# A hand-written table of steps in a 16-slot pass is reordered, and one VectorE step moves into the scan

## The chip, the cores and the metric

The kernel runs on one core of a Trainium2 chip, everything in float32. The metric is the device time of one execution in microseconds (us); the median of three runs is shown. The profile is of one execution. Its engines are called PE (TensorE, matmuls), DVE (VectorE), ACT (ScalarE), POOL (GpSimd) and SP (SyncE, which here issues transfers). Each runs its own instructions strictly in order and waits on semaphores for the others.

## The reference

Four layers follow one another on x of shape (32, 128, 512) with a context of the same shape: grouped attention, a non-local block, an RWKV block and a cross-attention block with an MLP. The change touches the third. Its core is a recurrence over the 128 tokens for each of 32 heads of 16 channels:

```python
xa = _ln(x, ln1_w, ln1_b)                      # steps x2, stats, whiten, n1
sx = concat([state - xa[:, :1], xa[:, :-1] - xa[:, 1:]])   # shift
xxx = tanh((xa + sx * maa_x) @ maa_w1); xxx = einsum(xxx, maa_w2)   # h, a0, a1, m4
w = exp(-exp(time_decay + tanh(xw @ td_w1) @ td_w2))       # td, w
r, k, v, g = xr @ Wr.T, xk @ Wk.T, xv @ Wv.T, silu(xg @ Wg.T)
def step(s, rkvw):
    a = k_t[..., :, None] * v_t[..., None, :]
    out = einsum('bhi,bhij->bhj', r_t, u * a + s)
    return a + w_t[..., :, None] * s, out
x1 = x + groupnorm(out) * g @ Wo.T                         # gn_*, gate, o0, o1
xc = _ln(x1, ln2_w, ln2_b); rr = sigmoid(xr2 @ Wfr.T); kk = relu(xk2 @ Wfk.T) ** 2
return x1 + rr * (kk @ Wfv.T)                              # fk, fr, fv
```

## The kernel before

The program has three stages, one after another: phase_a (layers one and two), phase_b (layer three) and phase_c (layer four). phase_b handles the 32 batches in 16 groups of two. It does not step through the tokens: the tokens of a batch are paired in blocks of 2, 4, 8, ... 128, and for each block size one set of matmuls (a score) gives what the first half of a block sends to its second. The scan of one group is therefore 16 slots: for batch 0 six scores (block halves h = 2, 4, 8, 16, 32, 64 in slots 0 to 5), PRODUCT in slot 6 (scores by values) and TURNED in slot 7 (a transpose and the add into the output `o`); slots 8 to 15 are the same for batch 1.

A scan is a chain. A score (L1316) fills pS, which is one buffer. DVE copies it out through a mask for h = 2, 4, 8 (`copy_predicated`, L1661), ACT for h = 16, 32, 64 (L1485); POOL meanwhile scales R (`move_r`, L1814) and kT (`move_k`, L1819) for the next score. Only then may the next score run.

To fill the time, each slot's scan work is followed on every engine by steps of other groups, from the table SLOTS_OF. A pass of the loop (one scan, 16 slots) works for four groups at once: letter "p" is the projection for the next group, "l" the late projections of the group being scanned, "f" what follows the scan for the group before, "e" the last steps of the group before that. Passes are numbered from 0 by the group that is scanned. In the first and last passes, where a step has no group, units of phase_c's key and value projections stand in its place.

The table also sets the order of the four PSUM banks in pR. Each step that writes such a bank is an item (function `fills`); items take banks in turn, four in the ring, and an item may start when the item four places before it has been read out by ACT or DVE. The items of a0 and a1 are m0 to m3, four each; `project` on PE takes all four banks ahead of its first matmul:

```python
banks = [fill(pe, R_, pR, i, m, h, moved=[("h", 0)]) for m in MIXES]
```

The steps that matter here, by their lines on PE: fv (L1212, reads s_Wfv), v0x and v0y (L1212, s_Wv; the x half and the y half of one item), u (L1294, L1296), ut (L1302), n1 and gate (L1221), g (L1199), h (L1239, L1244), a0 and a1 (L1255), o0 and o1 (L1212, b_wWo), td (L1279), k (L1199). On DVE: a0 and a1 are eight instructions of L1617, the add of TURNED is L1667, o0 and o1 one of L1707 each. own0 and own1, for batch 0 and 1, make the token's own and its neighbour's part of the output: three DVE instructions (L1640, L1642, L1645). They write `o`, and the add of TURNED comes on top.

Of the kernel before, what the change touches and what calls it, by code (L numbers as in the profile page):

```python
# [14 lines left out]
ALU = mybir.AluOpType  # L15
# [4 lines left out]
P = 128  # L20
# [716 lines left out]
def phase_b(nc, dram, norm, kept):  # L737
# [5 lines left out]
    NH, HD = 32, 16  # L743
# [12 lines left out]

    LAG = {"p": 1, "l": 0, "f": -1, "e": -2}
    SLOTS_OF = [
        [("e", "fv0"), ("p", "x2"), ("l", "v0x")],
        [("e", "fv1"), ("p", "stats")],  # L760
        [("l", "u"), ("l", "v0y"), ("l", "ut")],
        [("p", "whiten"), ("f", "gn_mean"), ("p", "n1"), ("l", "v1"), ("l", "g0x"), ("f", "gn_var"), ("p", "shift")],
        [("f", "gn_div"), ("l", "g0y"), ("l", "g1x"), ("l", "g1y"), ("f", "gate")],
        [("p", "h"), ("l", "own0"), ("p", "a0")],
        [],
        [("p", "a1")],
        [("f", "o0"), ("f", "o1")],
        [("p", "td"), ("p", "sum3"), ("p", "k0x"), ("f", "stats")],
        [("p", "sum2"), ("p", "w"), ("p", "k0y"), ("p", "k1x")],
        [("f", "whiten"), ("p", "k1y"), ("f", "n2")],  # L770
        [("p", "m4"), ("p", "r0"), ("l", "own1")],
        [("f", "shift"), ("p", "r1"), ("p", "first")],
        [("p", "uk"), ("f", "fk0")],
        [("f", "fk1"), ("f", "fr0"), ("f", "fr1")],
    ]

    def fills(kind, step):

        name = {"gate": "gn"}.get(step, step)
        if step[-1] == "x" or step in ("sum3", "sum2", "x2", "stats", "whiten", "shift", "uk", "first", "own0", "own1") or step[:3] == "gn_":  # L780
            return []
        if name[0] == "a":
            return [((m, int(name[1])), "dve") for m in MIXES]
        name = name.rstrip("y")
        who = "dve" if name[0] in "mgo" and name != "gn" or name[:2] == "fv" else "act"
        if name in ("td", "u"):
            return [((name, 0), who)]
        if name in ("n1", "h", "ut", "w", "m4", "gn", "n2"):
            return [((name, h), who) for h in range(2)]
        return [((name[:-1], int(name[-1])), who)]  # L790
# [36 lines left out]
    with ExitStack() as ctx:  # L827
# [22 lines left out]
        x1g, wyg, x2 = kept["x1g"], kept["wyg"], sb("x2", [P, G, D])  # L850
# [8 lines left out]
        v_pad, v_last = (sb(n, [P, G, NH // 2, 3 * HD]) for n in ("v_pad", "v_last"))  # L859
        usum, s0 = sb("usum", [P, G, 2, NH]), pair("s0", [P, KC, G, HD])  # L860
# [330 lines left out]
        def _(pe):  # L1191
# [31 lines left out]
                    mm.then_inc(*ring.filled.up())  # L1223

            def project(i, par, s):
                if s in ("sum3", "sum2", "own0", "own1"):
                    return
                if s == "n1":
                    if not (i + -1).exists():
# [17 lines left out]
                elif s[0] == "a":  # L1247

                    h = int(s[1])
# [287 lines left out]
        def _(dve):  # L1537
# [42 lines left out]
            def project(i, par, s):  # L1580
                if s[-1] == "x" or s in ("sum3", "sum2"):
                    return
                if s == "stats":
                    dve.wait_ge(*x2_ready.all(i))
                    statistics(i, wyg, 0)
                elif s == "whiten":
                    if (i + -1).exists():
                        dve.wait_ge(*R_.full(i + -1, "u", 0))
                    whiten(i, wyg, 0)
                elif s == "shift":  # L1590
                    if (i + -1).exists():
                        dve.wait_ge(*xm_ready.all(i + -1))
                    shift(R_, i, 0)
                    mix(u0, "L2_xattn_maa_x", 0).then_inc(*u0_ready.up())
                elif s == "m4":
                    dve.wait_ge(*R_.full(i, "td", 0))
                    dve.wait_ge(*R_.full(i, "m4", G - 1))
                    first = R_.bank("m4", 0)
                    assert R_.bank("m4", G - 1) == first + G - 1
                    groups = pR[:, first:first + G, :]  # L1600
                    for c in range(KC):
                        ins = nc.vector.scalar_tensor_tensor(out=xm[4][:, c, :].rearrange("p (g t) -> p g t", g=G), in0=groups[:, :, c * T:c * T + T],
                                                             scalar=col("L2_xattn_maa_stack", c, 4),
                                                             in1=sx[0][:, c, :].rearrange("p (g t) -> p g t", g=G), op0=ALU.add, op1=ALU.mult)
                        if c == 1:
                            ins.then_inc(*m4_half.up())
                    ins.then_inc(*R_.emptied["dve"].up(G))
                elif s[0] == "a":
                    h = int(s[1])
                    if h == 0 and (i + -1).exists():  # L1610
                        dve.wait_ge(*R_.full(i + -1, "v", 1))
                        dve.wait_ge(*R_.full(i + -1, "g", 1))
                    for j, name in enumerate(MIXES):
                        bank = take(dve, R_, pR, i, name, h)
                        for m in range(2):
                            c = 2 * h + m
                            ins = nc.vector.scalar_tensor_tensor(out=xm[j][:, c, :], in0=bank[:, m * TOK:m * TOK + TOK],  # L1617
                                                                 scalar=col("L2_xattn_maa_stack", c, j), in1=sx[0][:, c, :], op0=ALU.add, op1=ALU.mult)
                        ins.then_inc(*R_.emptied["dve"].up())
                elif s[0] == "g":  # L1620
                    h = int(s[1])
                    bank = take(dve, R_, pR, i, "g", h)
                    dve.wait_ge(*tanh_g(i, h + 1))

                    gate = gT[par][:, 2 * h:2 * h + 2, :].rearrange("p m n -> p (m n)")
                    nc.vector.scalar_tensor_tensor(out=gate, in0=gate, scalar=1.0, in1=bank, op0=ALU.add, op1=ALU.mult).then_inc(*R_.emptied["dve"].up())
                elif s[:3] == "own":
                    g = int(s[3])

                    def of_heads(tile):  # L1630
                        return tile[:, g, :, :].rearrange("p n (z j) -> p n z j", j=HD)[:, :, 0:3:2, :]

                    def sums(which):
                        return usum[:, g, which, :].rearrange("p (n e) -> p n e", e=2).unsqueeze(3).to_broadcast([P, NH // 2, 2, HD])

                    if (i + -1).exists():
                        dve.wait_ge(*R_.full(i + -1, "gn", 1))
                    dve.wait_ge(*R_.out(i, max("ut", "v", key=lambda name: R_.at[(name, 1)]), 1))
                    own = o[:, g, :].rearrange("p (n e j) -> p n e j", e=2, j=HD)
                    nc.vector.tensor_tensor(own, of_heads(v_pad), sums(0), ALU.mult).then_inc(*own_ready.up())  # L1640
                    dve.wait_ge(*v_moved[g](i, 16))
                    nc.vector.tensor_tensor(of_heads(v_last), of_heads(v_last), sums(1), ALU.mult).then_inc(*last_ready.up())  # L1642
                    dve.wait_ge(*own_ready(i, g + 1))
                    dve.wait_ge(*last_ready(i, 2 * g + 1))
                    nc.vector.tensor_tensor(own, own, of_heads(v_last), ALU.add).then_inc(*last_ready.up())  # L1645
                elif s == "uk":
                    dve.wait_ge(*R_.out(i, "r", 1))
                    odd, even = (tile[:, :, :].rearrange("p c (n two) -> p c n two", two=2) for tile in (rT, kT[par]))
                    nc.vector.tensor_tensor(rk1[:, :, :], odd[:, :, :, 1], even[:, :, :, 0], ALU.mult)
                    for c in range(KC):  # L1650
                        ins = nc.vector.scalar_tensor_tensor(out=ruk[:, c, :], in0=rT[:, c, :], scalar=col("L2_xattn_u", c), in1=kT[par][:, c, :],
                                                             op0=ALU.mult, op1=ALU.mult)
                    ins.then_inc(*ruk_ready.up())

            def scan(i, par, n):
                g, k = divmod(n, SLOTS)
                if k in SCORES and SCORED[k] < RECT:
# [706 lines left out]
```

## Time and profile before

| what | value |
|---|---|
| median of 3 runs | 4189.55 us (4188.99 to 4189.92) |
| the profiled execution, its span | 4189.92 us, 4187.9 us |
| mean granted TensorE clock | 0.981 of full speed |
| PE busy | 3971.5 us, 95% |
| DVE, ACT, POOL busy | 54%, 36%, 34% |
| phase_b's scans | about 1149 to 2685 us |

Busy is the time in which an engine runs an instruction. A wait is an engine's idle time ahead of an instruction; the trace names the instruction of another engine that ended it. The granted clock is what the chip allows TensorE: 1.00 is 2.4 GHz, 0.5 is 1.2 GHz.

### The profile page before, as it was taken

The page shows a single profiled execution, that of the slowest core. Times are in us where ns is not written, and L with a number is a line of the kernel's source. Part 1 is how long each engine was busy: PE and PEld are TensorE (multiplying, and loading weights), DVE is VectorE, ACT ScalarE, POOL GpSimd, SP SyncE. Part 2 cuts the span into 40 slices and gives each one's busy share as a digit, 9 for nine tenths or more (in the row PEclk, how much of TensorE's full clock was granted, in tenths as well). Part 3 has the DMA queues.
Part 4 walks back from the last instruction along what each step waited for, and adds up shares of the span by engine and source line. Part 5 has one row for each costly group of instructions (what it writes and reads, how often), then busy time and mean ns, then how long its engine had stood idle before and what let it go on. Part 6 is the DMA issues. An engine that isn't in the chain of part 4 may idle for free. (4 is left out here: it accounts for less than half of the span.)

```text
span 4187.9 us, 78498 instructions
## 1 busy us (share of the span) xinstructions
PE 3971.5 (95%) x30176; PEld 2492.2 (60%) x30176; DVE 2254.8 (54%) x2705; ACT 1503.1 (36%) x2622; POOL 1405.5 (34%) x1178
## 2 busy tenths in 40 slices
PE   6999999997999999999999999978999999999998
PEld 5666666664666666666666667644544544545443
DVE  3666666664267777766777774325433434434430
ACT  2555555554234434444344433212222322312220
POOL 2333333342254555554554553103121211211210
PEclk8999999998999999999999999988999999999999
DMA  3221222211411001000110002132011010110100
GB/s 102 77 82 65 70 79 79 67 65 66 138 70 51 31 31 41 31 31 31 34 45 33 31 31 83 71 109 109 1 42 37 5 41 3 39 42 1 42 10 10
DMA packets 123637, 212.18 MB, mean 51 GB/s; under 512 B 19296, under 2 KB 39776, under 8 KB 121760
## 3 DMA queue, kind: packets, MB, share of 16 engines
q1 hardware_dynamic: 120736, 200.80, 13.9%
q8 instruction: 279, 4.57, 0.4%
q10 hardware_dynamic: 2560, 6.29, 0.4%
q14 instruction: 62, 0.51, 0.0%
HBM read 125.24 MB, written 67.11 MB: 46 GB/s over the span
## 5 line engine op out<-in xcount | busy, mean ns | idle before, releaser
L2118 PE MATMUL c_pR<-c_proj_w,c_fcT 128*128 128x512 f32 x1024 | 460.0, 597 | 7.2 <-PEq L1965 3.2
L2058 PE MATMUL c_pR<-s_Wfr,c_fc_w 128*128 128x512 f32 x1024 | 458.8, 598 | 5.7 <-ACTq L1965 1.9
L1661 DVE COPY_PREDICATED b_A<-b_mask,b_pS 128x2048 f32<-128x2048 uint32 x96 | 304.4, 3171 | 184.7 <-PE b_pS L1316 183.7
L718 POOL TENSOR_TENSOR a_S<-a_S,a_negmax 128x2048 f32<-128x2048 f32 x64 | 230.9, 3608 | 489.9 <-DVE a_negmax L652 489.9
L1814 POOL TENSOR_TENSOR b_R<-b_R,b_Wh 128x512 f32<-128x512 f32 x192 | 220.1, 1146 | 503.8 <-PE b_pS L1316 503.8
L2058 PEld LDWEIGHTS c_pR<-s_Wfr,c_fc_w 128*128 128x128 f32 x1024 | 191.9, 191 | 246.1 <-issue 241.4
L2118 PEld LDWEIGHTS c_pR<-c_proj_w,c_fcT 128*128 128x128 f32 x1024 | 189.2, 190 | 235.3 <-issue 224.1
L2128 ACT ACTIVATE c_fcT<-c_pR,s_vec 128x512 f32<-128x512 f32 x128 | 88.0, 688 | 609.7 <-PE c_pR L2058 580.9
L2229 DVE TENSOR_TENSOR c_res<-c_res,c_pR 128x512 f32<-128x512 f32 x128 | 88.0, 688 | 399.8 <-PE c_pR L2118 374.9
L2255 POOL TENSOR_TENSOR c_S<-c_S,c_negmax 128x1024 f32<-128x1024 f32 x64 | 121.3, 1895 | 524.3 <-DVE c_negmax L2201 524.3
L1316 PE MATMUL b_pS<-b_R,b_kT 32*128 32x128 f32 x6144 | 228.2, 285 | 42.1 <-POOL b_kT L1819 27.6
L1316 PEld LDWEIGHTS b_pS<-b_R,b_kT 32*128 32x128 f32 x6144 | 191.2, 187 | 127.0 <-issue 76.6
L1772 POOL TENSOR_TENSOR b_xm<-b_xm,b_xT 128x512 f32<-128x512 f32 x160 | 195.1, 1242 | 96.5 <-DVE b_xm L1617 73.8
L648 DVE SCALAR_TENSOR_TENSOR a_S<-a_pS,a_mask 128x2048 f32<-128x2048 f32 x64 | 146.3, 2285 | 144.3 <-PE a_pS L433 144.2
L1485 ACT ACTIVATE b_A<-b_pS 16x512 f32<-16x512 f32 (+2 forms) x224 | 199.8, 892 | 50.5 <-PE b_pS L1316 48.9
L566 ACT ACTIVATE a_probsT<-a_pR 128x512 f32<-128x512 f32 x256 | 138.1, 600 | 201.9 <-PE a_pR L442 201.5
L2209 DVE RECIPROCAL c_rec<-c_pR 128x256 f32<-128x256 f32 x64 | 112.4, 1757 | 158.2 <-PE c_pR L2103 153.9
L668 DVE RECIPROCAL a_rec<-a_pR 128x256 f32<-128x256 f32 x64 | 112.5, 1757 | 121.3 <-PE a_pR L457 116.4
L2240 POOL TENSOR_TENSOR c_rstd<-c_veps,c_half 128x1 f32<-128x1 f32 x64 | 41.0, 641 | 378.5 <-DVE c_veps L2168 378.5
L442 PEld LDWEIGHTS a_pR<-a_ident,a_S 128*128 128x128 f32 x1024 | 116.1, 144 | 58.5 <-issue 57.8
L652 DVE TENSOR_REDUCE a_negmax<-a_S 128x16 f32<-128x2048 f32 x64 | 146.3, 2286 | 2.2
L442 PE MATMUL a_pR<-a_ident,a_S 128*128 128x128 f32 x1024 | 137.0, 280 | 5.4 <-ACT a_probsT L566 3.0
(262 smaller groups left out, 7843.7 us busy)
## 6 DMA issues: line engine op xcount, KB each, us to landing
a_c<-ctx SPq DMA_DIRECT2D x16, 512.0 KB, 4.0
a_x<-x SPq DMA_DIRECT2D x16, 512.0 KB, 5.0
a_kexp<-a_kT SPq DMA_DIRECT2D x512, 16.0 KB, 1.8
mid_cT<-a_cT SPq DMA_DIRECT2D x16, 512.0 KB, 2.6
a_xl<-x SPq DMA_DIRECT2D x32, 256.0 KB, 2.7
a_cl<-ctx SPq DMA_DIRECT2D x32, 256.0 KB, 3.1
mid_x<-a_xl SPq DMA_DIRECT2D x32, 256.0 KB, 3.0
mid_wy<-a_wy SPq DMA_DIRECT2D x32, 256.0 KB, 2.1
```

The lines of the kernel that those rows point to most:

```text
L442: mm = nc.tensor.transpose(bank[:, i * T:i * T + T], S[n % 2][:, 8 * (s[1] == "b") + 4 * b + i, :], ident[:, :])
L566: nc.scalar.activation(probsT[n % 2][:, at:at + 4, :], bank.rearrange("p (h t) -> p h t", h=4), ACT.Exp).then_inc(*emptied["act"].up())
L648: nc.vector.scalar_tensor_tensor(out=S[n % 2][:, :, :], in0=pS[:, :, :].rearrange("p r (h t) -> p (r h) t", t=T), scalar=float(HD) ** -0.5 ...
L652: nc.vector.tensor_reduce(negmax[n % 2][:, :], S[n % 2][:, :, :], AX.X, ALU.max, negate=True).then_inc(*max_found.up())
L718: nc.gpsimd.tensor_tensor(S[n % 2][:, :, :], S[n % 2][:, :, :], negmax[n % 2][:, :].unsqueeze(2).to_broadcast([P, RH, T]), ALU.add)\
L1316: mm = nc.tensor.matmul(pS[:, r, c * P:c * P + P].rearrange("p (e n h) -> p e n h", e=2, h=h), kT[par][at, c, g * T:g * T + T], later, sta ...
L1485: ins = nc.scalar.activation(A[rows, :, 2 * h * b + h:2 * h * b + 2 * h], pS[rows, :, :].rearrange("p r (q t) -> p (r q) t", t=T // 2)[:, ...
L1661: nc.vector.copy_predicated(A[:, :, :].rearrange("p q (n two h) -> p q n two h", two=2, h=h)[:, :, :, 1, :], masks[h][:, :].bitcast(U32).r ...
L1772: nc.gpsimd.tensor_tensor(part, part, xT[0][:, 2 * h:2 * h + 2, :, 1:T + 1].rearrange("p k g t -> p (k g) t"), ALU.add)\
L1814: nc.gpsimd.tensor_tensor(later, later, decay, ALU.mult).then_inc(*r_moved.up())
L2058: mm = nc.tensor.matmul(bank, w[:, c, at * P:at * P + P], src[:, c, :], start=(c == 0), stop=(c == KC - 1))
L2118: mm = nc.tensor.matmul(bank, fcT[part % 2][:, m, g * T:g * T + T], proj_w[:, KC * part + m, :], start=(m == 0), stop=(m == KC - 1))
```

## The change

The rows of the table are written in another order: v0x from slot 0 to 1; whiten (p) from 3 to 2; gn_var to slot 4; gate from 4 to 5, behind h; a0 from 5 to 6, behind PRODUCT; o0 from 8 to 7, ahead of a1; td and sum3 from 9 to 8; k0y to 9; sum2 to 11; shift (f) to 14; fr0 from 15 to 14. The steps own0 and own1 are no longer in the table (before, slots 5 and 12): their three instructions now stand in TURNED itself (slots 7 and 15), in DVE's `scan`, directly ahead of its add.

```diff
     SLOTS_OF = [
-        [("e", "fv0"), ("p", "x2"), ("l", "v0x")],
...
-        [("p", "h"), ("l", "own0"), ("p", "a0")],
...
+        [("e", "fv0"), ("p", "x2")],
...
+        [("f", "o0"), ("p", "a1")],
...
     ]
...
                 elif k == TURNED:
+                    if g == 0:
+                        if (i + -1).exists():
+                            dve.wait_ge(*R_.full(i + -1, "gn", 1))
+                        dve.wait_ge(*R_.out(i, "ut", 1))
...
+                    own = o[:, g, :].rearrange("p (n e j) -> p n e j", e=2, j=HD)
+                    nc.vector.tensor_tensor(own, of_heads(v_pad), sums(0), ALU.mult).then_inc(*own_ready.up())
+                    dve.wait_ge(*v_moved[g](i, 16))
+                    nc.vector.tensor_tensor(of_heads(v_last), of_heads(v_last), sums(1), ALU.mult).then_inc(*last_ready.up())
+                    dve.wait_ge(*own_ready(i, g + 1))
+                    dve.wait_ge(*last_ready(i, 2 * g + 1))
+                    nc.vector.tensor_tensor(own, own, of_heads(v_last), ALU.add).then_inc(*last_ready.up())
                     dve.wait_ge(*last_ready(i, 2 * g + 2))
                     dve.wait_ge(*S_.full(i, "s", g, k))
                     nc.vector.tensor_tensor(o[:, g, :], o[:, g, :], pS[:, 1, :], ALU.add).then_inc(*S_.emptied["dve"].up())
```

The order of pass 1 shows the places. PE, slots 0 to 2, before (L1316 is a score; L1374 a unit that stands in for fv0 and fv1; L1212 is v0x, two halves of its four):

```order
L1316 MATMUL b_pS<-b_R,b_kT 128x128 x16
L1374 MATMUL b_pR<-s_Wfr,s_Wfv 128x512 x4
L1212 MATMUL b_pR<-s_Wv,b_xm 128x512 x2
L1316 MATMUL b_pS<-b_R,b_kT 128x128 x16
L1374 MATMUL b_pR<-s_Wfr,s_Wfv 128x512 x4
L1316 MATMUL b_pS<-b_R,b_kT 128x128 x16
```

and after:

```order
L1316 MATMUL b_pS<-b_R,b_kT 128x128 x16
L1374 MATMUL b_pR<-s_Wfr,s_Wfv 128x512 x4
L1316 MATMUL b_pS<-b_R,b_kT 128x128 x16
L1374 MATMUL b_pR<-s_Wfr,s_Wfv 128x512 x4
L1212 MATMUL b_pR<-s_Wv,b_xm 128x512 x2
L1316 MATMUL b_pS<-b_R,b_kT 128x128 x16
```

The L1212 row has gone from between the first two scores to between the second and the third.

PE, slots 5 to 9, before (L1239 and L1244 are h, L1255 is a0 and then a1, L1324 and L1329 PRODUCT, L1333 TURNED, L1212 o0 and o1, L1279 td):

```order
L1316 MATMUL b_pS<-b_R,b_kT 128x128 x16
L1239 MATMUL b_pR<-b_xn,b_w 128x256 x4
L1244 MATMUL b_pR<-b_xn,b_w 32x128 x8
L1255 MATMUL b_pR<-b_hid,b_w2a 128x256 x8
L1324 MATMUL b_pS<-b_R,b_s_wide 128x128 x4
L1329 MATMUL b_pS<-b_A,b_v_pad 32x128 x32
L1333 MATMUL b_pS<-s_ident,b_oT 128x128 x4
L1255 MATMUL b_pR<-b_hid,b_w2a 128x256 x8
L1316 MATMUL b_pS<-b_R,b_kT 128x128 x16
L1212 MATMUL b_pR<-b_wWo,b_z 128x512 x8
L1316 MATMUL b_pS<-b_R,b_kT 128x128 x16
L1279 MATMUL b_pR<-b_xm,b_td 64x128 x8
```

and after:

```order
L1244 MATMUL b_pR<-b_xn,b_w 32x128 x8
L1221 MATMUL b_pR<-s_ident,b_o 128x128 x8
L1324 MATMUL b_pS<-b_R,b_s_wide 128x128 x4
L1329 MATMUL b_pS<-b_A,b_v_pad 32x128 x32
L1255 MATMUL b_pR<-b_hid,b_w2a 128x256 x8
L1333 MATMUL b_pS<-s_ident,b_oT 128x128 x4
L1212 MATMUL b_pR<-b_wWo,b_z 128x512 x4
L1255 MATMUL b_pR<-b_hid,b_w2a 128x256 x8
L1316 MATMUL b_pS<-b_R,b_kT 128x128 x16
L1212 MATMUL b_pR<-b_wWo,b_z 128x512 x4
L1279 MATMUL b_pR<-b_xm,b_td 64x128 x8
L1316 MATMUL b_pS<-b_R,b_kT 128x128 x16
```

The transpose of `o` (gate, L1221) stands behind h, a0 behind PRODUCT, and o0 between TURNED and a1; one half of the L1212 work and td are left between the scores of slots 8 and 9.

DVE, slots 5 to 9, before (L1617 is a0 and a1, L1661 a score's copy, L1707 the adds of o0 and o1):

```order
L1700 SCALAR_TENSOR_TENSOR b_z<-b_z,b_gT 128x512 x2
L1640 TENSOR_TENSOR b_o<-b_v_pad,b_usum 128x512
L1642 TENSOR_TENSOR b_v_last<-b_v_last,b_usum 128x16x2x16
L1645 TENSOR_TENSOR b_o<-b_o,b_v_last 128x512
L1617 SCALAR_TENSOR_TENSOR b_xm<-b_pR,s_vec,b_sx 128x256 x8
L1667 TENSOR_TENSOR b_o<-b_o,b_pS 128x512
L1617 SCALAR_TENSOR_TENSOR b_xm<-b_pR,s_vec,b_sx 128x256 x8
L1661 COPY_PREDICATED b_A<-b_mask,b_pS 128x1024x2
L1707 TENSOR_TENSOR b_x<-b_x,b_pR 128x512 x2
L1661 COPY_PREDICATED b_A<-b_mask,b_pS 128x512x4
```

and after (the lines are numbered anew: own0 is L1657, L1659, L1662, the add of TURNED L1665, that of o0 L1705, the copy L1642):

```order
L1698 SCALAR_TENSOR_TENSOR b_z<-b_z,b_gT 128x512 x2
L1617 SCALAR_TENSOR_TENSOR b_xm<-b_pR,s_vec,b_sx 128x256 x8
L1657 TENSOR_TENSOR b_o<-b_v_pad,b_usum 128x512
L1659 TENSOR_TENSOR b_v_last<-b_v_last,b_usum 128x16x2x16
L1662 TENSOR_TENSOR b_o<-b_o,b_v_last 128x512
L1665 TENSOR_TENSOR b_o<-b_o,b_pS 128x512
L1705 TENSOR_TENSOR b_x<-b_x,b_pR 128x512
L1617 SCALAR_TENSOR_TENSOR b_xm<-b_pR,s_vec,b_sx 128x256 x8
L1642 COPY_PREDICATED b_A<-b_mask,b_pS 128x1024x2
L1705 TENSOR_TENSOR b_x<-b_x,b_pR 128x512
L1642 COPY_PREDICATED b_A<-b_mask,b_pS 128x512x4
```

Own0 has gone from ahead of a0's eight instructions to behind them, and two adds now stand between it and a1's eight.

## Rows read from the trace of the kernel before

**Rows 1.** The profile's first line, and PE's busy time, share and instructions.

```profile
span 4187.9 us, 78498 instructions
...
PE 3971.5 (95%) x30176; PEld 2492.2 (60%) x30176; DVE 2254.8 (54%) x2705; ACT 1503.1 (36%) x2622; POOL 1405.5 (34%) x1178
```

**Rows 2.** Stretches: length, busy per engine, granted clock, DMA: passes 2-13, 7, 8.

```profile
1325.80:2459.70 1133.90, 1086.71 (x10489) 766.09 (x10488) 812.95 (x1044) 481.29 (x840) 596.74 (x600) 0.99 0.10 34
1796.14:1889.96 93.82, 89.86 (x875) 63.19 (x874) 67.83 (x87) 40.08 (x70) 49.93 (x50) 1.00 0.10 35
1889.96:1985.12 95.16, 91.23 (x875) 64.77 (x875) 67.04 (x87) 40.07 (x70) 49.46 (x50) 0.98 0.10 34
...
1907.10:1910.60 3.50, 3.50 (x40) 3.28 (x41) 3.01 (x4) 1.62 (x3) 1.44 (x1) 0.55 0.96 321
```

**Rows 3.** PE's waits in passes 2 to 13: total us, times, longest.

```profile
PE b_pS L1316 <- POOL b_kT L1819: 22.1, 12, 1.9
PE b_pS L1316 <- POOL b_R L1814: 9.8, 12, 0.8
PE b_pS L1333 <- ACT b_oT L1490: 8.6, 12, 0.7
PE b_pR L1255 <- ACT b_hid L1413: 4.5, 12, 0.4
```

**Rows 4.** PE in pass 7: start, length, line, operands, [idle before <- who ended it].

```profile
1797.27 3.70 PE L1212 MATMUL b_pR<-s_Wfv,b_xT 128*128 128x512 f32 x8
1800.81 1.88 PE L1212 MATMUL b_pR<-s_Wv,b_xm 128*128 128x512 f32 x4
...
1813.29 1.17 PE L1316 MATMUL b_pS<-b_R,b_kT 32*128 32x128 f32 x32 [1.84 <-POOL b_kT L1819]
...
1837.48 0.66 PE L1333 MATMUL b_pS<-s_ident,b_oT 128*128 128x128 f32 x4 [0.72 <-ACT b_oT L1490]
1838.31 1.15 PE L1255 MATMUL b_pR<-b_hid,b_w2a 32*128 32x256 f32 x16 [0.18 <-issue]
1840.27 1.19 PE L1316 MATMUL b_pS<-b_R,b_kT 32*128 32x128 f32 x32 [0.81 <-POOL b_R L1814]
1841.39 7.13 PE L1212 MATMUL b_pR<-b_wWo,b_z 128*128 128x512 f32 x16
1848.46 1.17 PE L1316 MATMUL b_pS<-b_R,b_kT 32*128 32x128 f32 x32
1849.56 1.09 PE L1279 MATMUL b_pR<-b_xm,b_td 128*64 128x128 f32 x16
```

**Rows 5.** DVE in pass 7, slots 0 and 5 to 8, the same columns.

```profile
1797.52 4.78 DVE L1661 COPY_PREDICATED b_A<-b_mask,b_pS 128x2048 f32<-128x2048 uint32 x1 [10.84 <-PE b_pS L1316]
...
1831.13 1.76 DVE L1640 TENSOR_TENSOR b_o<-b_v_pad,b_usum 128x512 f32<-128x512 f32 x1
1832.82 0.68 DVE L1642 TENSOR_TENSOR b_v_last<-b_v_last,b_usum 128x512 f32<-128x512 f32 x1
1833.53 0.69 DVE L1645 TENSOR_TENSOR b_o<-b_o,b_v_last 128x512 f32<-128x512 f32 x1
1834.14 3.22 DVE L1617 SCALAR_TENSOR_TENSOR b_xm<-b_pR,s_vec,b_sx 128x256 f32<-128x256 f32 x8
...
1839.45 3.23 DVE L1617 SCALAR_TENSOR_TENSOR b_xm<-b_pR,s_vec,b_sx 128x256 f32<-128x256 f32 x8 [0.59 <-PE b_pR L1255]
1842.59 4.74 DVE L1661 COPY_PREDICATED b_A<-b_mask,b_pS 128x2048 f32<-128x2048 uint32 x1
1847.11 0.74 DVE L1707 TENSOR_TENSOR b_x<-b_x,b_pR 128x512 f32<-128x512 f32 x1
```

**Rows 6.** PE ahead of the first scan: a1 directly behind a0.

```profile
1101.59 1.82 PE L1255 MATMUL b_pR<-b_hid,b_w2a 32*128 32x256 f32 x16 [3.47 <-DVE b_xm L1617]
```

**Rows 7.** DVE in pass 7, slot 12: own1's second instruction.

```profile
1866.99 1.66 DVE L1642 TENSOR_TENSOR b_v_last<-b_v_last,b_usum 128x512 f32<-128x512 f32 x1
```

**Rows 8.** The copy's line in pass 15: ns shortest/median/longest, starts.

```profile
L1661 DVE COPY_PREDICATED b_A<-b_mask,b_pS x6: 2371/2377/4753, 2556.6 to 2645.3; 128x2048 f32<-128x2048 uint32 x6
```

More of the change, by code:

```diff
@@ L758, in phase_b @@
     SLOTS_OF = [
-        [("e", "fv0"), ("p", "x2"), ("l", "v0x")],
[L760 to L763, printed above, removed]
-        [("p", "h"), ("l", "own0"), ("p", "a0")],
[L765 to L774, printed above, removed]
[16 rows of a table added]
     ]
@@ L779, in fills @@
         name = {"gate": "gn"}.get(step, step)
-        if step[-1] == "x" or step in ("sum3", "sum2", "x2", "stats", "whiten", "shift", "uk", "first", "own0", "own1") or step[:3] == "gn_":
+        if step[-1] == "x" or step in ("sum3", "sum2", "x2", "stats", "whiten", "shift", "uk", "first") or step[:3] == "gn_":
             return []
@@ L1225, in project @@
             def project(i, par, s):
-                if s in ("sum3", "sum2", "own0", "own1"):
+                if s in ("sum3", "sum2"):
                     return
@@ L1626, in project @@
                     nc.vector.scalar_tensor_tensor(out=gate, in0=gate, scalar=1.0, in1=bank, op0=ALU.add, op1=ALU.mult).then_inc(*R_.emptied["dve"].up())
[L1627 to L1645, printed above, removed]
                 elif s == "uk":
@@ L1664, in scan, with of_heads, sums @@
                 elif k == TURNED:
+                    if g == 0:
+                        if (i + -1).exists():
+                            dve.wait_ge(*R_.full(i + -1, "gn", 1))
+                        dve.wait_ge(*R_.out(i, "ut", 1))
+                    def of_heads(tile):
+                        return tile[:, g, :, :].rearrange("p n (z j) -> p n z j", j=HD)[:, :, 0:3:2, :]
+                    def sums(which):
+                        return usum[:, g, which, :].rearrange("p (n e) -> p n e", e=2).unsqueeze(3).to_broadcast([P, NH // 2, 2, HD])
+                    own = o[:, g, :].rearrange("p (n e j) -> p n e j", e=2, j=HD)
[5 more added lines that the diff above has]
+                    nc.vector.tensor_tensor(own, own, of_heads(v_last), ALU.add).then_inc(*last_ready.up())
                     dve.wait_ge(*last_ready(i, 2 * g + 2))
```

14 rows, old and new, of the table SLOTS_OF are left out of this document.

## The prediction

> **What bounds the kernel now.** I read the page's first line and busy shares first: one core, span 4187.9 us inside an execution of 4189.92, and TensorE (PE) busy 95% of it [rows 1]. The changed steps all lie in the second stage, so I then took the stretch of its twelve regular passes (1325.8 to 2459.7 us). PE is busy 1086.71 of 1133.90 us there [rows 2]. PE works in program order, so a pass lasts as long as its matmuls plus the waits in front of them. The list of PE's waits gives 22.1, 9.8, 8.6 and 4.5 us over twelve passes [rows 3]; with a small one of about 0.17 a pass that is 3.92 us a pass: 1.84 ahead of the score of slot 3 (POOL is late), 0.37 ahead of a0 (its input comes from ACT), 0.72 ahead of TURNED of slot 7, 0.18 ahead of a1, 0.81 ahead of the score of slot 8 [rows 3, 4]. Everything else on PE is back to back. So this is a sum of waits: those that go against those that come. The matmuls are the same in number and shape, and DVE, ACT and POOL do the same work, with slack overall.
>
> One more thing is seen there. A pass lasts 93.82 us or 95.16 with equal waits; the longer one holds 3.5 us at a granted clock of 0.55, so nearly all of it at 1.2 GHz in place of 2.4, right behind the 1.84 us wait [rows 2]. 1133.90 less twelve times 93.82 is 8.1, so six of the twelve have such a fall, at 1.34 us each; pass 1 has one too. Seven make 9.4 us.
>
> **The change, part by part.** I call the step that follows a slot's scan work by its name in the table.
>
> *v0x leaves slot 0 for slot 1.* The score of slot 1 may not start before DVE has copied the score of slot 0 out of its only PSUM buffer. PE finished slot 0's score at 1797.3, the copy ran from 1797.52 for 4.78, to 1802.30 [rows 5]. PE fills that with fv0 (to 1800.97) and v0x (to 1802.69) [rows 4]: covered by 0.3 us. Without v0x, PE is there at 1800.97 and waits until 1802.30 plus a handover of 0.15 to 0.2 (PE's end to the copy's start took 0.2): **+1.5 us**, call it wait A. It stands in all 16 passes.
>
> The same 1.8 us of v0x now stand between scores 1 and 2, ahead of the wait of 1.84 [rows 4]. What ends that wait is POOL, which stands behind DVE's statistics of the norm, and these behind fv1; none of it depends on v0x. So PE comes 1.81 later to the same release: **-1.84**, and about 0.05 is left.
>
> *Gate, h and a0.* h now stands before gate, and a0 behind PRODUCT. hid is long there by then: **-0.37**. a0 takes about what a1 does, 1.15 us; its matmuls lie between PRODUCT and TURNED and hide ACT's 0.72 [rows 4]: **-0.72**, and a1's **-0.18** goes as well.
>
> *own0 goes behind a0 on DVE, and o0 goes ahead of a1 on PE.* This is the costly part. The ring of four PSUM banks follows the table. Before, a1's four banks were those of a0, and own0 ran ahead of a0, while PE was busy with h and a0. Now the items read a0 (m0 to m3), o0, a1 (m0 to m3), so m3 of a1 takes the bank of o0, and the code takes all four banks before the first matmul of a1. DVE's order is: 8 instructions of a0, three of own0, the add of TURNED, the add of o0. From the end of a0's matmuls: the eight take 3.2 (3.22 from 1834.14, and 3.23 from 1839.45, where a1's matmuls end [rows 4, 5]); the first pass of the stage shows PE itself waiting 3.47 us for exactly these eight [rows 6]. Own0's three are 1831.13 to 1834.22, 3.09 us, of which the first took 1.76 where the others took 0.68 and 0.69 [rows 5]; own1's second took 1.66 [rows 7]. Uncrowded that is 2.05, crowded 3.1 to 3.5. POOL works during the new place (a move of R, the state, two sums), so I take 3.2. Two adds at about 0.7 each, less overlaps, 1.3; handover 0.15. Sum 3.2 + 3.2 + 1.3 + 0.15 = 7.85. PE has TURNED 0.66 and o0 (half of the 7.13 of o0 and o1) [rows 4], 4.15 with overlaps. Wait B is 7.85 - 4.15: **+3.7 us**. Ends: 2.6 with uncrowded own0, 4.1 with every one of its three held up some more.
>
> The Trainium skill, page "SBUF — State Buffer", section "Who interferes with whom", says that a VectorE instruction with both inputs in SBUF and a GpSimd one that reads SBUF shut each other out, the first one holding the port to its end. The trace agrees: the same multiplication took 0.68 and 1.76 us. By that rule own0 would lie at the crowded end in its new place, and B nearer 3.9; were the rule void, 2.6.
>
> *Only o1 and td are left between the scores of slots 8 and 9.* The first copy of group 1 is again the long one, 4.74 us, and on DVE it stands behind a1's eight instructions: a1 began at 1838.31, the copy ended at 1847.33, 9.02 later [rows 4, 5]. PE had o0 and o1, 7.13, in between, and 0.81 of waiting, so it came at 1848.46 and waited for nothing. Now from a1's start PE has 1.15 + 1.17 + 3.57 + 1.09, less 0.2 of overlap, 6.8; the release comes at 9.02 + 0.15. Wait C: **+2.4 us**. The **0.81** of slot 8 goes, since B gives POOL time. C could be 2.0 at the least, if a1's first bank is ready early.
>
> *The rest.* The fr0, k0y, whiten, n2, sum2 and shift moves leave PE's neighbours with work: own1 (about 3.4 us of DVE) fits between uk and the add of TURNED, which nobody needs before the next pass; fr0 and fk1 change places with fr1 behind both. I count 0 for them; the cover is the 7 us of fk1 and fr1.
>
> **The sum.** A pass: 1.5 + 3.7 + 2.4 - 3.9 = +3.7 us. a0 and a1 exist in scan passes 0 to 14: 15 x 3.7 = 55.5. Pass 15 has A alone, +1.5. In the pass before the first scan, a unit of other work now stands between a0 and a1 and takes the place of the 3.47 wait: -3.5. That is +53.5. The clock: seven falls behind the 1.84 wait go, -9.4. Behind the new waits there is no row; the nearest is that 1.84 us of waiting brought a fall in about half of the passes. B is twice as long, so I let it fall in each, but B's fall slows mostly a1 and a score under DVE's 3.2 us and costs about 0.7; C's falls in half of the passes cost 1.34: 15 x (0.7 + 0.67) = 20. Net +10.5. Ends: -9.4 (never), and +31 (both waits, or C and A, in each pass at full price, 40 less 9.4). So 4189.9 + 53.5 + 10.5 = 4254 for the profiled execution, which stood 0.4 above the median shown: I say 4252.
>
> The Trainium skill, page "TensorE: Matmul & The Clock Gate", section "HAM oscillation — how this bites in real kernels", says that a loop whose pauses let the clock fall pays for it in every iteration. The trace agrees by half: six of twelve passes paid 1.34 us. By that rule B and C would each be paid for in every pass, which is the second rival below.
>
> **The rivals.**
> 1. The waits are smaller: own0 runs uncrowded (B 2.6, -16) and the clock does not fall (-9.4 in place of +10.5). 4189.9 + 53.5 - 16 - 9.4 = 4218. For it: own0's second and third took 0.68 and 0.69. Against: POOL has four operations in that place. Chance 0.17 (up to 4235).
> 2. The clock falls in every pass at full price, and own0 is held up three times (B 4.1, +6): 4189.9 + 53.5 + 6 + 31 = 4280. For it: three waits within 45 us of each pass instead of one. Against: falls behind B lie under DVE's work. Chance 0.13.
> 3. Not slower: the two long copies (4.78, 4.74) are long only because POOL works beside them, and in the new order they take 2.4 like the other four. Then A is nothing and C is 2.4 - 2.4 = 0; a pass is 3.7 - 3.9 = -0.2, 15 of them -3, with -3.5 and -9.4: 4174. It decides from the point at which the first copy takes under about 3.5. Against: in pass 15, where POOL has none of the sums of a0, a1 and m4, the longest of the six copies still took 4.753 us at a median of 2.377 [rows 8]. Chance 0.04.
> 4. The reordering gives back what it costs: B is covered because DVE gets to o0's bank before PE does, and only A and C stand against 3.9. That is 0.0 a pass, or 4180 to 4195 with the edges. It needs a ring order other than the one in the code. Chance 0.05, of which 0.03 falls within 0.2%.
>
> **How the numbers follow.** The forecast, 4235 to 4270, has 0.60. Below it 0.17, above 0.13, the two on the other side 0.09, rest unknown. The range 4214 to 4284 leaves out rivals 3 and 4 and a little at either end. Within 0.2% (8.4 us), about what a measurement here can tell from no change, 0.04; faster 0.06; slower 0.90.
>
> **What would show it.** In the changed kernel's list of PE's waits: the score line waiting for the DVE copy, about 1.5 (16 times) and 2.4 us (15 times), a1's line waiting for DVE (the o0 add) 3.7 us, and none for POOL's 1.84. Passes of about 97.5 us at full clock and 98 to 100 with falls. Own0's three instructions on DVE between a0's eight and the add of TURNED, 2.1 or 3.2 us together. The forecast is wrong if a1 waits under 2 us, if the copy behind slot 0's score is short, or if the last third of a pass, slots 10 to 15, shows a wait that I put at 0.

## The result, and the profile after

The changed kernel takes 4258.03 us (median of 4 runs, 4250.38 to 4264.97) where the kernel before took 4189.74 (the three runs of the table above and one more); the ratio is 1.0165, with a 95% interval of 1.0149 to 1.0181. It is slower by 1.65%. The profiled execution took 4252.37 us, 62.5 more than that of before.

PE's line of the profile, which answers to [rows 1]:

```profile
span 4250.3 us, 78494 instructions
PE 3984.5 (94%) x30176; PEld 2504.9 (59%) x30176; DVE 2213.1 (52%) x2705; ACT 1505.8 (35%) x2622; POOL 1416.7 (33%) x1178
```

The same number of matmuls, busy for 13 us more, and DVE busy for 42 us less, so more work on DVE is not the cause. The stretches, as in [rows 2]: passes 2 to 13, then passes 7 and 9, and 6.8 us at the low clock in pass 7, which begin 1.5 us before a1's wait ends (length, busy time per engine, granted clock, DMA):

```profile
1328.10:2515.98 1187.88, 1101.73 (x10489) 776.82 (x10488) 780.35 (x1044) 483.64 (x840) 605.11 (x600) 0.97 0.10 32
1823.26:1922.49 99.23, 92.07 (x875) 64.96 (x875) 64.91 (x87) 40.31 (x70) 50.51 (x50) 0.97 0.09 33
2021.73:2120.02 98.29, 91.14 (x875) 64.02 (x874) 65.01 (x87) 40.30 (x70) 50.30 (x50) 0.98 0.10 33
1870.20:1877.00 6.80, 5.34 (x50) 4.04 (x51) 4.52 (x11) 0.00 (x0) 2.28 (x3) 0.50 0.00 0
```

The twelve passes take 1187.88 us in place of 1133.90 [rows 2]: 54.0 more, 4.5 a pass. PE's waits in them, as in [rows 3]:

```profile
PE b_pR L1255 <- DVE b_x L1705: 47.2, 12, 3.9
PE b_pS L1316 <- DVE b_A L1642: 30.6, 24, 1.6
PE b_pR L1212 <- DVE b_xm L1617: 4.3, 12, 0.4
PE b_pS L1316 <- ACT b_A L1485: 2.3, 12, 0.2
PE b_pS L1316 <- POOL b_kT L1817: 0.6, 4, 0.2
```

They sum to 85.0 us in place of about 47 [rows 3]: 38 of the 54 are waits. The other 16 are matmuls at the lower clock. Of the rows of before only the one for POOL's kT is left, with 0.6 us in place of 22.1; a1 (L1255) now waits for the add of o0, and the scores for the copies of slots 0 and 8. Pass 7 on PE, as in [rows 4] (start, length, instruction, wait before it and who ended it):

```profile
1829.64 1.17 PE L1316 MATMUL b_pS<-b_R,b_kT 32*128 32x128 f32 x32 [1.56 <-DVE b_A L1642]
...
1840.34 1.17 PE L1316 MATMUL b_pS<-b_R,b_kT 32*128 32x128 f32 x32 [0.15 <-POOL b_kT L1817]
...
1861.93 1.15 PE L1255 MATMUL b_pR<-b_hid,b_w2a 32*128 32x256 f32 x16
1863.01 0.66 PE L1333 MATMUL b_pS<-s_ident,b_oT 128*128 128x128 f32 x4
1864.03 3.70 PE L1212 MATMUL b_pR<-b_wWo,b_z 128*128 128x512 f32 x8 [0.36 <-DVE b_xm L1617]
1871.66 2.09 PE L1255 MATMUL b_pR<-b_hid,b_w2a 32*128 32x256 f32 x16 [3.93 <-DVE b_x L1705]
1873.53 1.93 PE L1316 MATMUL b_pS<-b_R,b_kT 32*128 32x128 f32 x32
1875.38 4.51 PE L1212 MATMUL b_pR<-b_wWo,b_z 128*128 128x512 f32 x8
1879.82 1.09 PE L1279 MATMUL b_pR<-b_xm,b_td 128*64 128x128 f32 x16
1881.88 1.17 PE L1316 MATMUL b_pS<-b_R,b_kT 32*128 32x128 f32 x32 [0.96 <-DVE b_A L1642]
```

Read it as a chain: a0 ends at 1863.08, o0 at 1867.73, and PE then stands until 1871.66. Behind that, a1 takes 2.09 us where it took 1.15, and the score 1.93 where it took 1.17: the clock is down. It fell at about 1870.2, some 2.5 us into the wait, and came back at 1877.0. DVE in the same place, as in [rows 5]:

```profile
1863.10 3.23 DVE L1617 SCALAR_TENSOR_TENSOR b_xm<-b_pR,s_vec,b_sx 128x256 f32<-128x256 f32 x8 [1.62 <-PE b_pR L1255]
1866.24 0.78 DVE L1657 TENSOR_TENSOR b_o<-b_v_pad,b_usum 128x512 f32<-128x512 f32 x1
1866.95 1.66 DVE L1659 TENSOR_TENSOR b_v_last<-b_v_last,b_usum 128x512 f32<-128x512 f32 x1
1868.65 1.55 DVE L1662 TENSOR_TENSOR b_o<-b_o,b_v_last 128x512 f32<-128x512 f32 x1
1870.32 0.69 DVE L1665 TENSOR_TENSOR b_o<-b_o,b_pS 128x512 f32<-128x512 f32 x1
1870.92 0.68 DVE L1705 TENSOR_TENSOR b_x<-b_x,b_pR 128x512 f32<-128x512 f32 x1
1873.77 3.23 DVE L1617 SCALAR_TENSOR_TENSOR b_xm<-b_pR,s_vec,b_sx 128x256 f32<-128x256 f32 x8 [2.16 <-PE b_pR L1255]
1876.91 4.75 DVE L1642 COPY_PREDICATED b_A<-b_mask,b_pS 128x2048 f32<-128x2048 uint32 x1
```

Own0 takes 1866.24 to 1870.20, 3.96 us, with POOL's two sums of a0 beside it:

```profile
1866.43 3.21 POOL L1770 TENSOR_TENSOR b_xm<-b_xm,b_xT 128x512 f32<-128x512 f32 x2
```

Three questions were left for experiments. Is it own0's place, o0's place, or both together that make the wait of a1? Why is own0 twice as long there? And is anything of the loss elsewhere in the table? Each kernel below was timed beside runs of the kernel before on the same chip; those runs had medians of 4182 to 4185 us there, so the ratio is what is to be compared.

### The profile page after: what moved, and what is told of

Read it like the earlier page. It is cut to its first block and busy times, and to the rows that moved or that the text cites. A ratio compares the mean times of both kernels' runs of the same rounds, so it can differ in the third digit from the quotient of the medians.

```text
span 4250.3 us, 78494 instructions
## 1 busy us (share of the span) xinstructions
PE 3984.5 (94%) x30176; PEld 2504.9 (59%) x30176; DVE 2213.1 (52%) x2705; ACT 1505.8 (35%) x2622; POOL 1416.7 (33%) x1178
## 5 line engine op out<-in xcount | busy, mean ns | idle before, releaser
L1642 DVE COPY_PREDICATED b_A<-b_mask,b_pS 128x2048 f32<-128x2048 uint32 x96 | 304.5, 3172 | 155.3 <-PE b_pS L1316 154.8
L1316 PEld LDWEIGHTS b_pS<-b_R,b_kT 32*128 32x128 f32 x6144 | 203.6, 196 | 128.8 <-issue 105.9
L1316 PE MATMUL b_pS<-b_R,b_kT 32*128 32x128 f32 x6144 | 236.7, 292 | 45.3 <-DVE b_A L1642 38.2
L1770 POOL TENSOR_TENSOR b_xm<-b_xm,b_xT 128x512 f32<-128x512 f32 x160 | 212.4, 1350 | 124.0 <-DVE b_xm L1617 106.9
```

Source lines behind the costliest of these rows:

```text
L1316: mm = nc.tensor.matmul(pS[:, r, c * P:c * P + P].rearrange("p (e n h) -> p e n h", e=2, h=h), kT[par][at, c, g * T:g * T + T], later, sta ...
L1642: nc.vector.copy_predicated(A[:, :, :].rearrange("p q (n two h) -> p q n two h", two=2, h=h)[:, :, :, 1, :], masks[h][:, :].bitcast(U32).r ...
L1770: nc.gpsimd.tensor_tensor(part, part, xT[0][:, 2 * h:2 * h + 2, :, 1:T + 1].rearrange("p k g t -> p (k g) t"), ALU.add)\
```

## The experiments

### own0 and own1 in TURNED, the rest of the table as before

```diff
-        [("p", "h"), ("l", "own0"), ("p", "a0")],
+        [("p", "h"), ("p", "a0")],
...
-        [("p", "m4"), ("p", "r0"), ("l", "own1")],
+        [("p", "m4"), ("p", "r0")],
```

with the changed kernel's code of TURNED.

> The table of before, and only own0 and own1 moved into TURNED, ahead of its add. Theory (the waits of PE are what changed, and own0 costs only where it delays the release of a buffer): the scores' buffer is released later, since DVE does a0's eight (3.2 us), own0 (about 4.1 us when crowded, as in the changed kernel) and the add (0.65) from the end of a0; that is 8.1 us after it, where the score of slot 8 started 6.5 us after it before. So the wait ahead of the score of slot 8 grows from 0.81 to about 2.4 us, a1 does not wait longer, and the other waits stay: +1.6 us a pass, 4189.7 + 24 = about 4214, up to 4235 if the clock falls more often. Rival 1 (the table alone is to blame): 4190. Rival 2 (own0's place is the whole loss): 4258.

Measured: ratio 1.0012 (1.0003 to 1.0022), so 5 us and not 24. The wait ahead of the score of slot 8 went from 0.81 to 0.92 only. DVE in pass 7 of this kernel shows why:

```profile
1840.10 0.69 DVE L1657 TENSOR_TENSOR b_o<-b_v_pad,b_usum 128x512 f32<-128x512 f32 x1
1840.71 0.68 DVE L1659 TENSOR_TENSOR b_v_last<-b_v_last,b_usum 128x512 f32<-128x512 f32 x1
1841.42 0.69 DVE L1662 TENSOR_TENSOR b_o<-b_o,b_v_last 128x512 f32<-128x512 f32 x1
1842.23 0.69 DVE L1665 TENSOR_TENSOR b_o<-b_o,b_pS 128x512 f32<-128x512 f32 x1
```

Here own0 takes 2.0 us, since POOL's sums of a0 end at 1840.24 and it next starts at 1841.87. The move of own0 alone is nearly free; my number had carried over the crowded time of another order. The 5 us (the interval allows 1 to 9) are more than the 1.6 us that 0.11 a pass make. In the profiled execution eight of the twelve regular passes had a fall of the clock where the one of before had six; whether that is the rest was not tested. Rival 2 (own0's place is the whole loss) falls. Rival 1 (the table alone) is what the next experiment tests.

### The changed kernel with own0 ahead of a0

```diff
-        [("p", "a0")],
+        [("l", "own0"), ("p", "a0")],
...
-        [("p", "m4"), ("p", "r0")],
+        [("p", "m4"), ("p", "r0"), ("l", "own1")],
```

with own0 and own1 as steps, as in the code of before.

> The changed kernel with own0 ahead of a0 again (slot 6) and own1 behind r0 (slot 12). Theory: own0 then runs partly during PRODUCT and a0's matmuls, but pushes a0's eight back by 1.5 to 2.5 us; o0 then waits for a0's first bank about 2 us in place of 0.36 and a1 for o0's bank 0.2 to 1.2 in place of 3.93: 1.2 to 2.2 us saved, partly given back by the wait ahead of the score of slot 9 (1.0 grows towards 2.4). Passes of 96.5 to 98, in all about 4236 (4222 to 4248). Rival (own0 is all of the new wait): a1 and o0 wait for nothing, 4195. Rival (own0's place does not matter): 4258.

Measured: ratio 1.0059 (1.0042 to 1.0076), some 25 us above before where I expected about 46, and 32 at the least. PE's waits in its middle 1000 us (about ten and a half passes):

```profile
PE b_pS L1316 <- DVE b_A L1661: 41.7, 21, 2.5
PE b_pR L1255 <- DVE b_x L1707: 8.3, 10, 0.9
PE b_pR L1212 <- DVE b_xm L1617: 5.9, 10, 0.6
```

a1 waits 0.8 in place of 3.93, o0 0.6 in place of 0.36 (I had expected 2), and the score of slot 9 waits 2.46 in place of 0.96. Own0 runs uncrowded there, 1847.43 to 1849.44 in one pass, and so pushes a0's eight back by little, which is what I had wrong. With that the passes are 95.5 us at the full clock; only the first few show falls of the clock. So own0's place in this table is worth 1.65% less 0.59%, two thirds of the loss, although it cost 0.12% in the table of before: it costs that much only together with the new order of the other steps. And the wait for the copy of slot 9 that the prediction had put at 2.4 is there when the clock stays up.

### The changed kernel with o0 back in slot 8

```diff
-        [("f", "o0"), ("p", "a1")],
-        [("f", "o1"), ("p", "td"), ("p", "sum3")],
+        [("p", "a1")],
+        [("f", "o0"), ("f", "o1"), ("p", "td"), ("p", "sum3")],
```

> The changed kernel with o0 back in slot 8, ahead of o1, so that a1's banks are those of a0 again; own0 stays behind a0. Theory (DVE's row of work between a0 and the copy is the bound, not the bank of o0 as such): a1 waits about 2.7 us for a0's eight, and the score of slot 8 about 3.4 us for own0 and the add; the score of slot 9 does not wait. 6.2 us of waits there, against 4.3 and 1.0 plus a long fall of the clock now: passes of 98 to 100, in all 4245 to 4275, about 4260. Rival (the bank of o0 makes the wait): the 3.93 goes with nothing in its place, 4200.

Measured: ratio 1.0202 (1.0185 to 1.0219): the slowest of all. PE in one of its passes:

```profile
1878.86 1.15 PE L1255 MATMUL b_pR<-b_hid,b_w2a 32*128 32x256 f32 x16 [2.71 <-DVE b_xm L1617]
1883.73 2.09 PE L1316 MATMUL b_pS<-b_R,b_kT 32*128 32x128 f32 x32 [3.72 <-DVE b_o L1665]
1885.75 9.36 PE L1212 MATMUL b_pR<-b_wWo,b_z 128*128 128x512 f32 x16
```

The bank of o0 no longer takes part, and a1 waits 2.71 for a0's eight, the score 3.72 for own0 and the add. Expected were 2.7 and 3.4. The 7.1 us of o0 and o1 took 9.36 at the low clock. So the ring bank is only where the wait shows; the bound is DVE's row of work between a0 and the next buffer that PE wants, and what PE has to do meanwhile. The run also says that own0 is dear here without o0's new place. What is left different in these slots from the first experiment, where own0 was cheap, is above all a0 in slot 6, behind PRODUCT, in place of slot 5; no run moves a0 alone.

### The changed kernel with v0x back in slot 0

```diff
-        [("e", "fv0"), ("p", "x2")],
-        [("e", "fv1"), ("p", "stats"), ("l", "v0x")],
+        [("e", "fv0"), ("p", "x2"), ("l", "v0x")],
+        [("e", "fv1"), ("p", "stats")],
```

> The changed kernel with v0x back in slot 0. Theory: the wait of 1.55 us ahead of the score of slot 1 goes and that of 1.84 us ahead of the score of slot 3 comes back, so the passes stay as they are within 0.3 us: 4258 (4252 to 4268, the upper part if the clock falls behind the 1.84 as it did before). Rival (the wait of slot 1 is a loss of its own): 16 x 1.55 less, 4233.

Measured: ratio 1.0164 (1.0141 to 1.0186), the same as the changed kernel. The 1.55 went and the 1.84 came back, in every pass. The rival (a loss of 25 us of its own) falls.

### Only v0x moved, in the table of before

```diff
-        [("e", "fv0"), ("p", "x2"), ("l", "v0x")],
-        [("e", "fv1"), ("p", "stats")],
+        [("e", "fv0"), ("p", "x2")],
+        [("e", "fv1"), ("p", "stats"), ("l", "v0x")],
```

> The table of before with only v0x moved from slot 0 to slot 1. Theory: the wait of 1.84 ahead of the score of slot 3 is exchanged for 1.55 ahead of the score of slot 1 and 0.15 left of the other; a pass is 0.1 to 0.2 us shorter, and the falls of the clock behind the 1.84 either go (up to 1.3 us a pass less) or turn up behind the 1.55: 0 to -15 us against before. Rival (the new wait adds to the old): +25 us.

Measured: ratio 0.9995 (0.9986 to 1.0005), no change that can be told. Regular passes of the profiled execution took 93.7 to 93.8 us each, without the falls of before. That execution, at 4173.55 us, was the fastest of the ten, and the median of the ten is that of before.

### Only slots 8 to 15 reordered

The table of before with the moves of td, sum3, k0y, sum2, shift, fr0 and the whiten of letter f (slot 11 to 10, which the list of moves above leaves out).

```diff
-        [("p", "td"), ("p", "sum3"), ("p", "k0x"), ("f", "stats")],
-        [("p", "sum2"), ("p", "w"), ("p", "k0y"), ("p", "k1x")],
-        [("f", "whiten"), ("p", "k1y"), ("f", "n2")],
...
+        [("f", "stats"), ("p", "k0x"), ("p", "k0y")],
+        [("f", "whiten"), ("p", "w"), ("p", "k1x")],
+        [("p", "k1y"), ("p", "sum2"), ("f", "n2")],
...
```

> The table of before, with only the changed kernel's order of slots 8 to 15 (td, sum3, k0y, sum2, whiten, shift, fr0 moved; o0 and o1 stay in slot 8, own0 and own1 stay steps). The prediction counted these moves at nothing. Theory: 0 to 0.2 us a pass (the changed kernel shows 0.19 ahead of the score of slot 12, for ACT): equal to before within 0.1%, at most 5 us more. Rival (the unexplained part of the loss sits here): 0.5 us a pass or more, 8 us and up.

Measured: ratio 1.0016 (1.0007 to 1.0026), 7 us. The profile shows the one new wait, 0.18 us ahead of the score of slot 12 for ACT, in each pass (about 3 us in all):

```profile
PE b_pS L1316 <- ACT b_A L1485: 1.8, 10, 0.2
```

That is over the 5 us I had given as the most, and short of the rival's 8; the interval allows either. Some 4 us of it have no wait to show, and their cause stays open. The profiled execution was the slowest of its ten, at 4203 us, and ten of its twelve regular passes had a fall of the clock behind the 1.84, at about 1.5 us each, where the one of before had six. How many the other executions had is not known. The prediction's 0 for this part was a little low.

### The changed kernel, with POOL's sums of a0 later

POOL does both pairs of sums in one go, once DVE has read out a1's first bank.

```diff
+                    if s == "a1":
+                        pool.wait_ge(*R_.out(i, "m0", 1))
-                    for name, h in {"a0": SUMMED[0:2], "a1": SUMMED[2:4], ...
+                    for name, h in {"a0": [], "a1": SUMMED[0:4], ...
```

> The changed kernel, but POOL makes the two sums of a0 only when DVE has read out a1's first bank, so that POOL is idle while DVE runs own0. The work is the same. Theory (own0's three took 0.78, 1.66 and 1.55 us in the changed kernel because POOL's sums stand in their way): they take 0.7 each again, own0 2.05 in place of 4.0, and a1's wait for o0's bank falls from 3.93 to about 1.9; the clock falls less behind it, and the wait ahead of the score of slot 9 grows from 1.0 towards 2.4. About 2 us a pass less, perhaps with another 1 of the clock: 15 x 2 to 3 = 30 to 45 below the changed kernel, 4213 to 4228 beside 4258. Rival (own0 is long for another reason, its place behind a0): a1's wait stays at 3.9, and 4258 or, since POOL comes later to td's input, more.

Measured: ratio 1.0126 (1.011 to 1.0141), 16 us below the changed kernel's 1.0165. Own0's and own1's three lines over the whole run (ns shortest, median, longest):

```profile
L1657 DVE TENSOR_TENSOR b_o<-b_v_pad,b_usum x32: 675/680/790, 1191.9 to 2727.3; 128x512 f32<-128x512 f32 x32
L1659 DVE TENSOR_TENSOR b_v_last<-b_v_last,b_usum x32: 674/679/683, 1192.5 to 2727.9; 128x512 f32<-128x512 f32 x32
L1662 DVE TENSOR_TENSOR b_o<-b_o,b_v_last x32: 691/692/1354, 1193.3 to 2728.7; 128x512 f32<-128x512 f32 x32
```

and PE's waits in its middle 1000 us:

```profile
PE b_pR L1255 <- DVE b_x L1705: 20.9, 10, 2.1
PE b_pR L1279 <- POOL b_xm L1772: 7.2, 10, 1.2
```

Own0 is back at 2.05 us and a1's wait at 2.1, both as expected. So POOL's sums made own0 long, and 1.85 us of the 3.93 are theirs. The saving in time is about half of the least that I expected (30 to 45). One reason is that td (L1279) now waits for the later sums, 0.7 us a pass, and that the copy wait grew a little: a part of the wait moved on to POOL. The other is the clock: in the twelve regular passes of the profiled execution the waits are 12 us less than in the changed kernel, but PE is busy for 1104.1 us and not less than the 1101.7 there. The falls that I had expected to shrink stayed.

The Trainium skill, page "SBUF — State Buffer", section "Who interferes with whom", has the rule behind this: a VectorE instruction with both inputs in SBUF and a GpSimd instruction that reads SBUF keep each other out. This experiment agrees, with 0.68 us against 1.66 for the same multiplication.

### A faster kernel: the statistics behind the copy of slot 2

From the kernel before, against its 1.84 us wait.

```diff
-        [("e", "fv1"), ("p", "stats")],
-        [("l", "u"), ("l", "v0y"), ("l", "ut")],
-        [("p", "whiten"), ("f", "gn_mean"), ("p", "n1"), ("l", "v1"), ("l", "g0x"), ("f", "gn_var"), ("p", "shift")],
-        [("f", "gn_div"), ("l", "g0y"), ("l", "g1x"), ("l", "g1y"), ("f", "gate")],
+        [("e", "fv1")],
+        [("l", "u"), ("l", "v0y"), ("l", "ut"), ("p", "stats")],
+        [("f", "gn_mean"), ("l", "v1"), ("l", "g0x"), ("p", "whiten"), ("f", "gn_var"), ("p", "n1")],
+        [("f", "gn_div"), ("p", "shift"), ("l", "g0y"), ("l", "g1x"), ("l", "g1y"), ("f", "gate")],
```

> A try at a faster kernel, from before: DVE's statistics (step stats) go behind the copy of slot 2, and in slot 3 v1 and g0x go ahead of n1, with gn_var ahead of n1 and shift behind gn_div, so that nothing waits for the later statistics. Theory: the score of slot 3 then waits only for the copy of slot 2, which starts when fv1 is read out: the 1.84 goes and with it the falls of the clock behind it (0.6 a pass); up to 0.6 may come back ahead of h, which waits for shift and for two banks. 15 x 1.5 to 2.4 = 22 to 36 us less than before, about -0.7%. Rival (the chain moves on: gn_div, shift and the tanh of g are late instead): no change or slower by up to 15 us.

Measured: ratio 0.9941 (0.9927 to 0.9954), 25 us faster than before, as expected. The 1.84 is gone and with it the falls of the clock in the regular passes. What came back is not ahead of h but ahead of PRODUCT, and POOL is why. POOL in one pass:

```profile
1825.49 3.38 POOL L1814 TENSOR_TENSOR b_R<-b_R,b_Wh 128x512 f32<-128x512 f32 x1 [5.80 <-PE b_pS L1316]
```

and PE behind it:

```profile
1830.60 1.16 PE L1324 MATMUL b_pS<-b_R,b_s_wide 128*128 128x128 f32 x8 [0.94 <-POOL b_R L1835]
```

The move of R took 3.38 us where it took 1.05 before, beside five DVE instructions in a row with two SBUF inputs each, the two of z (L1700) and the three of own0 (L1640 to L1645).

### And own0 in TURNED on top of it

The table above without its own0 and own1, with the changed kernel's code of TURNED.

> The faster kernel (statistics behind the copy of slot 2) and on top of it own0 and own1 inside TURNED, as in the changed kernel. There POOL's move of R behind the score of slot 5 took 3.38 us in place of 1.05, because DVE ran seven instructions with two on-chip inputs in a row beside it (the gates, z, own0), and PRODUCT waited 0.94 us for the join that follows. Theory: without own0 in that row POOL gets in earlier, the 0.94 goes, and own0 costs about 0.1 us a pass in its new place, as in the table of before: 15 x 0.8 = 12 us less than 4160, about 4148, ratio to before 0.991. Rival (the gates and z alone hold POOL back as long): 4160, or 2 us more.

Measured: 4144.84 us, ratio 0.9903 (0.9886 to 0.9919), 1% faster than before and the fastest kernel here. Its waits of PE in twelve passes:

```profile
PE b_pS L1316 <- POOL b_R L1812: 11.1, 12, 0.9
PE b_pS L1333 <- ACT b_oT L1490: 8.6, 12, 0.7
PE b_pR L1255 <- ACT b_hid L1413: 4.4, 12, 0.4
PE b_pR L1255 <- issue: 0.9, 5, 0.2
```

The move of R, which now has only the two of z beside it, is shorter, though longer than 1.05 still:

```profile
1806.64 2.17 POOL L1812 TENSOR_TENSOR b_R<-b_R,b_Wh 128x512 f32<-128x512 f32 x1 [5.80 <-PE b_pS L1316]
```

The 0.94 ahead of PRODUCT went, the wait of slot 8 grew by 0.1, and passes take 91.7 us. So one part of the studied change, own0 inside TURNED, is a gain where DVE crowds POOL ahead of a0, and the larger part of a loss in the changed kernel, where it stands behind a0 and POOL crowds DVE.

## Why the prediction was right, point by point

- **What bounds the kernel.** Right: with the same matmuls, time followed PE's waits and its clock, in all ten variants of the kernel.
- **The waits that go.** The 0.37, 0.72, 0.18 and 0.81 are gone, and 1.84 became 0.15 or less (0.05 predicted).
- **Wait A**, 1.5 predicted, 1.55 measured, 16 times. That it trades with the 1.84 was confirmed by two experiments, in either table.
- **Wait B**, 3.7 predicted: 3.93 ahead of a1 and 0.36 ahead of o0, 4.3 together. Two terms were off: own0 took 4.0 us and not 3.2, as two of its three instructions were held up; and that o0 itself waits for a0's first bank was not in the sum.
- **Wait C**, 2.4 predicted, 0.96 measured. This step missed. The copy ended 1.0 later than I said, 10.0 us after a1's start (1871.66 to 1881.66) and not 9.02, because a1's matmuls ran at the low clock and DVE began 2.1 after its start rather than 1.1. PE came later by more: at the low clock a1, the score and o1 took 8.2 us and not 5.8. With the clock up the wait is 2.46, as the experiment with own0 early shows.
- **The rest at 0.** 0.18 or 0.19 a pass ahead of the score of slot 12, 3 us in all, and 7 us (3 to 11) by the timed experiment. The moves of slots 2 to 5 (whiten, the gn steps, gate) were not run alone: no wait of the changed kernel stands there but the 0.15.
- **The first pass.** From the stage's first matmul to the first scan there are 91.9 us where there were 96.7: 4.8 less, 3.5 predicted, but that is near by luck. PE there, in the changed kernel:

```profile
1092.37 1.15 PE L1255 MATMUL b_pR<-b_hid,b_w2a 32*128 32x256 f32 x16 [0.87 <-ACT b_xn L1532]
1094.43 3.70 PE L1374 MATMUL b_pR<-s_Wfr,b_wWo 128*128 128x512 f32 x8 [0.92 <-DVE b_xm L1617]
1099.11 1.15 PE L1255 MATMUL b_pR<-b_hid,b_w2a 32*128 32x256 f32 x16 [0.98 <-DVE b_xn L1737]
```

  The unit between a0 and a1 hides only a part: in place of the 3.47 there are 0.92 ahead of the unit and 0.98 ahead of a1, and a0 waits 0.87 where it waited 0.46, so the waits of that stretch fell by 1.1. The other 3.7 are matmuls that ran at the low clock in the execution of before and not in this one: 2.6 behind the place of the 3.47 (a1 took 1.82 and takes 1.15, the unit 9.33 and takes twice 3.70) and 1.3 at the stage's very start, where nothing was changed.
- **The clock**, +10.5 net predicted, about +20 measured. The fall at B is 6.8 us long at 0.50 in most passes, not 3.4, and comes in every regular pass: 99.2 us with it, 98.3 with the short one, where matmuls and waits alone would make 97.0. So it costs 1.3 or 2.2 us a pass in place of the 1.37 that I had taken for both falls. I had put the fall at B at 0.7, as DVE's work covers a part: 2.2 less the 1.4 by which C is smaller is 0.8. One fall of before was missed in the count: pass 14 has one as well, so eight go, 10.7 us and not 9.4.
- **The sum.** Scan passes 0 to 14 took 1475.1 us in place of 1406.4, 68.7 more; predicted were 55.5 and 10.5, 66.0. That is closer than its terms: C is 1.4 a pass too high, B 0.6 too low and the clock some 0.7 a pass too low. For C and the clock it is one effect seen twice: what the low clock added to PE's work behind B is what C lacked. That B's miss and the rest made up the difference is luck. (The prediction's own 4254 less 0.4 is 4253.6, and it said 4252.) The stretch ahead of the stage, where no code changed, was 3.9 us shorter in this execution, with less of it at the low clock, and is chance.

## What to carry to other kernels

A step of another engine is free only where the bounding engine has other work to do until its next buffer is released. Before moving such a step, count that engine's whole row of work from its last input to the next release, with the neighbour that may hold it up, against what the bounding engine does meanwhile. What a move costs in one order says little of another: own0's cost 0.12% in the table of before and 1.06% in the changed one, since there a neighbour crowded it and PE had less to do beside it. And a wait on TensorE may be paid a second time in clock, part of which may hide in the next wait, so sum the two together; but look whether the clock falls at all. At 3.93 us a pass it fell in every regular pass, at 1.84 in some, and with own0 early, where PE waited 1.6 and 2.46 us, in none of the last ten regular passes.

## What the runs showed of the hardware that I had not expected

- The hold-up between DVE and POOL goes both ways and lasts over several instructions: own0 took 3.96 us beside two sums of POOL and 2.0 alone, and POOL's move took 3.38 us beside a row of DVE instructions and 1.05 before.
- At a wait of 3.93 us the granted clock fell for 6.8 us in most passes, in pass 7 from about 2.5 us into the wait on; behind one of 1.84 us it fell for 3.5 us in six of twelve passes of the kernel before, and in eight and ten of twelve of two others with that same wait. In two kernels with waits of 1.55, and of 1.6 and 2.46, it stayed up in twelve and in ten regular passes in a row.
- Four runs of the changed kernel lie 14.6 us apart, where four of the one before lay 1.1 us apart on that chip. Long waits alone do not make that: in the later runs those of before spread over 4177 to 4191 as well, and the slowest kernel here, with the longest waits, over 5 us. What set it is not known.
